# Layer-1 expert pairs: rows read in place by TensorE, side work in shorter pieces over all 48 pairs

## The chip, the cores and the metric

One Trainium2 chip, one of its cores. The metric is device time in microseconds of one execution. The engines are named as the profile names them: PE (TensorE, with PEld for its weight loads), DVE (VectorE), ACT (ScalarE), POOL (GpSimd), SP (SyncE, which here mainly issues transfers). A q behind a name means that engine's own queue.

## The reference

A network of two layers on 1024 tokens of width 256. Each layer adds to x an attention part multiplied by the silu of an expert part:

```python
for layer in (0, 1):
    xn = layernorm(x)
    x = x + attention[layer](xn) * silu(experts[layer](xn))
```

Layer 0 has softmax attention (16 heads of 128, RMS-normed queries and keys) and 32 experts of inner width 128 with a capacity limit. Layer 1 has gated linear attention (16 heads, then a norm per head, a gate, the product with Wo, a residual, an RMS norm and an MLP of width 704) and 64 experts of inner width 64 without a limit, 4 per token, beside two shared experts of inner width 256. The experts of layer 1:

```python
logits = flat @ router_w
topk_idx = top_k(logits + router_bias, 4)            # comb: softmax scores of these 4, normed, else 0
g = silu(einsum('nd,edf->nef', flat, wg))
u = einsum('nd,edf->nef', flat, wu)
routed = einsum('ne,nef,efd->nd', comb, g * u, wd)
shared = einsum('nsh,shd->nd', silu(flat @ swg) * (flat @ swu), swd)
```

## The kernel before

Numbers are kept as pairs of 16-bit tensors, a high and a low part, and each product is three matmuls (high by high, low by high, high by low). The program runs through layer 0's experts (to about 165 us), layer 0's attention (to 810), layer 1's linear attention (to 990), the **pair stage** (990 to 1140), and the MLP with the output (to 1201).

During layer 0's attention the weights of later stages are brought in, split and written back. Class SplitWeights does it chunk by chunk: SP loads a chunk with three transfers (L792, L793 for the expert weights, L800 for the rest), POOL waits for 48 counts (three transfers of 16) and splits it (L810 to L814), SP stores the parts to `split_gate_up`, `split_down`, `split_rest`.

Before the pair stage the tokens are sorted by expert into slots. `xTs` holds the sorted rows, transposed, high and low (4 blocks of 128 partitions by all slots). 64 experts and 32 windows for what runs over make 96 windows of 128 slots; two of them are a pair, which gives 48 pairs, q = 0 to 47. A table in DRAM gives each window's first slot, and the expert of an overflow window.

For each pair, class Blocks1 does this:

- SP loads the pair's weights into one of six buffers, when `y_ready` says that the pair six before is through.
- `copy_rows` (L1676) copies each window's 128x512 values out of `xTs` into `xw`, at an offset that a `value_load` (L1675) reads from the table: window 0 on POOL, window 1 on DVE, three pairs ahead, into four buffers.
- `gate_up` on PE (L1689) does 24 matmuls of 64 columns of weights, the two windows side by side in one bank (gate in columns 0 to 127, up behind it). It waits for weights, for both copies (`x_pool`, `x_dve`) and for `h_ready`, which says that the hidden values of the pair two before were made.
- `silu` on ACT (L1711) reads the gates; `hidden` on DVE multiplies (L1743), casts the high part (L1746) and subtracts to get the low part (L1748).
- `down` on PE (L1702, six matmuls), the output copy on ACT (L1721), the store to `block_outputs` (ACT's queue).

Beside it runs side work, hung on the pairs by their number in each engine's `side(q)`: the norm per head (DVE, q = 0, 1, 6, 9, 10, each step over all 128x2048 values at once: L2289 to L2302), the router's output slots and shares (Router1: `place_outputs`, `mix`, `share_out`, DVE, q = 11 to 20), the shared experts (Shared1: `gate_up` on PE every second pair from 0 to 14, then ACT, POOL; `down` from 25, L1595 to L1597), the turning of the gated heads (q = 16 to 19), the product with Wo (20 to 23, two tiles a pair), residual and second norm. Each engine's order is that of the program: on PE gate_up(q+2), down(q), side(q); on DVE hidden(q), copy_rows(q+3), side(q); on ACT silu(q+2), store(q-1), outputs(q), side(q); on POOL copy_rows(q) and the shared experts' hidden. Eight banks of PSUM: 0 to 3 for the pairs, 4 to 7 for all side work.

In the final block PE does 12 steps of the MLP (L2568 to L2570) and eight tiles of its down product (L2583 to L2585). POOL meanwhile gathers the pairs' outputs by token (L2525, 32 gathers). DVE's `take` (L2615) adds up four gathered rows per tile, all takes after the MLP's steps, and L2643, L2634, L2638 finish a tile.

## Time and profile before

| | |
|---|---|
| three runs | 1200.78, 1201.81, 1211.99 us; median 1201.81 |
| the profiled execution | 1202.97 us, of which the profile's span is 1201.2 |
| busy, share of the span | PE 87%, PEld 58%, DVE 72%, ACT 52%, POOL 50% |
| DMA | 165,424 packets, 119.89 MB, mean 100 GB/s |

Times in the trace are microseconds from the span's start. A busy PE is not a PE at its peak, since ends of matmuls are modelled; starts are the better measure there. In a view of waits each row says which engine and line waited for which, in total, how many times and the longest. In a timeline each row has the start, the length, engine, line, operation, output <- input, how many alike, and in brackets the idle time before it and what ended it.

### The profile page before, as it was taken

What the parts mean: (1) busy time and instruction counts of PE and PEld (TensorE: products, weight loads), DVE (VectorE), ACT (ScalarE), POOL (GpSimd) and SP (SyncE); (2) the same over time, 40 slices, a digit from 0 to 9 for tenths busy, and PEclk for the clock granted to TensorE, in tenths of its full rate; (3) what the DMA queues carried; (4) which work ended last, traced back from release to release, by engine and by line L of the source; (5) the groups of instructions that cost most, each with busy time, mean ns of one, the idle gap of its engine ahead of it and who ended that gap; (6) DMA issues with size and microseconds to landing.
All of it is one profiled execution on the core that took longest, in us unless ns stands there. A gap on an engine that the chain in (4) does not pass through costs nothing. (4 is left out here: it accounts for less than half of the span.)

```text
span 1201.2 us, 24513 instructions
## 1 busy us (share of the span) xinstructions
PE 1046.0 (87%) x8446; PEld 695.5 (58%) x8446; DVE 861.4 (72%) x1502; ACT 622.7 (52%) x1240; POOL 595.4 (50%) x449
## 2 busy tenths in 40 slices
PE   6776878999999999699999999989979768768696
PEld 4355666666666666466666666658724345356444
DVE  4968327778877887577787877874589947985648
ACT  3536137666666666466666666652431035435441
POOL 3540335577656775555586656534148105622173
PEclk9875799999999999899999999999989979989898
DMA  5135011676767553626745636452112245648832
GB/s 168 45 103 169 28 54 12 99 73 100 62 98 89 92 68 84 108 35 80 103 82 88 70 86 76 84 119 62 54 44 79 88 141 161 192 155 272 289 97 82
DMA packets 165424, 119.89 MB, mean 100 GB/s; under 512 B 30276, under 2 KB 158646, under 8 KB 165046
## 3 DMA queue, kind: packets, MB, share of 16 engines
q1 hardware_dynamic: 149430, 97.35, 42.6%
q10 hardware_dynamic: 12800, 12.58, 3.0%
q0 software_dynamic: 3072, 8.39, 2.1%
q8 instruction: 69, 1.13, 0.5%
q14 instruction: 53, 0.43, 0.2%
HBM read 81.90 MB, written 36.37 MB: 98 GB/s over the span
## 5 line engine op out<-in xcount | busy, mean ns | idle before, releaser
L1297 DVE TENSOR_REDUCE a_nmax<-psum 128x1 f32<-128x1024 f32 x128 | 156.0, 1219 | 88.5 <-PE psum L1145 68.7
L1303 DVE SCALAR_TENSOR_TENSOR a_pT<-psum,a_pT 128x512 f16<-128x512 f32 x256 | 164.6, 684 | 23.1 <-ACT a_pT L1240 18.4
L1240 ACT ACTIVATE a_pT<-psum 128x512 f16<-128x512 f32 x256 | 140.4, 604 | 23.7 <-PE psum L1156 12.2
L1058 POOL TENSOR_TENSOR a_rnorm<-a_ss,a_power 128x8 f32<-128x8 f32 x32 | 58.4, 1825 | 183.7 <-DVE a_ss L1273 183.7
L1232 ACT ACTIVATE a_ex<-psum,a_nmax 128x1024 f32<-128x1024 f32 x128 | 142.9, 1116 | 9.7 <-issue 9.2
L1156 PEld LDWEIGHTS psum<-ident,a_ex 128*128 128x128 f32 x1024 | 119.2, 141 | 27.3 <-DVE a_pT L1303 3.4
L1156 PE MATMUL psum<-ident,a_ex 128*128 128x128 f32 x1024 | 134.0, 273 | 0.1
L1127 PE MATMUL psum<-a_wh,xT_h 128*128 128x128 f16 (+1 forms) x512 | 115.8, 248 | 2.2 <-PEq L2696 2.0
L1128 PE MATMUL psum<-a_wl,xT_h 128*128 128x128 f16 (+1 forms) x512 | 115.8, 248 | 0.5 <-issue 0.4
L1129 PE MATMUL psum<-a_wh,xT_l 128*128 128x128 f16 (+1 forms) x512 | 115.7, 248 | 0.0
L1167 PE MATMUL psum<-a_pT,a_vh 128*128 128x512 f16 x256 | 98.2, 384 | 13.7 <-DVE a_of L976 12.7
L1168 PE MATMUL psum<-a_pT,a_vh 128*128 128x512 f16 x256 | 98.2, 384 | 0.0
L1169 PE MATMUL psum<-a_pT,a_vl 128*128 128x512 f16 x256 | 98.0, 383 | 0.0
L1209 ACT ACTIVATE sq<-psum 128x512 f32<-128x512 f32 x64 | 38.3, 599 | 99.7 <-PE psum L1129 99.7
L810 POOL TENSOR_TENSOR a_e_wh<-a_e_wf,a_lifts 128x768 f16<-128x768 f32 x47 | 69.0, 1468 | 34.1 <-DMA a_e_wf<-in_L_ffn_swd 15.8
L814 POOL TENSOR_TENSOR a_e_wh<-a_e_wf,a_e_wh 128x768 f16<-128x768 f32 x47 | 81.4, 1732 | 3.7
L1141 PE MATMUL psum<-a_qkTh 128*128 128x512 f16 x256 | 76.2, 379 | 2.7 <-issue 1.4
L1143 PE MATMUL psum<-a_qkTl,a_qkTh 128*128 128x512 f16 x256 | 76.1, 379 | 0.0
L1145 PE MATMUL psum<-a_qkTh,a_qkTl 128*128 128x512 f16 x256 | 76.1, 379 | 0.0
L1676 POOL COPY g_e_xw<-g_xTs 128x512 f16 x48 | 35.6, 741 | 74.6 <-PE psum L1689 54.4
L812 POOL TENSOR_TENSOR a_e_wf<-a_e_wf,a_lifts 128x768 f32<-128x768 f32 x47 | 69.0, 1468 | 3.7
L1216 ACT ACTIVATE a_qkTh<-psum,a_qk_scale 128x512 f16<-128x512 f32 x64 | 42.2, 685 | 53.1 <-PE psum L1114 53.1
(396 smaller groups left out, 2590.8 us busy)
## 6 DMA issues: line engine op xcount, KB each, us to landing
split_gate_up<-a_e_wh SPq DMA_DIRECT2D x64, 128.0 KB
a_rb<-row_scales SPq DMA_DIRECT2D x32, 256.0 KB, 4.1
g_e_gu<-split_gate_up SPq DMA_DIRECT2D x32, 256.0 KB, 3.2
block_outputs<-g_e_ym ACTq DMA_DIRECT2D x16, 512.0 KB, 4.2
split_rest<-a_e_wh SPq DMA_DIRECT2D x45, 128.0 KB
wf<-in_L_ffn_W_gate SPq DMA_DIRECT2D x32, 128.0 KB, 2.4
wf<-in_L_ffn_W_up SPq DMA_DIRECT2D x32, 128.0 KB, 2.5
wf<-in_L_ffn_W_down SPq DMA_DIRECT2D x32, 128.0 KB, 3.0
```

The costliest lines, as they stand in the source:

```text
L814: pool.tensor_tensor(low, whole, high, ALU.subtract).then_inc(self.ready, 1)
L1127: pe.matmul(dst, xh, wh, start=(c == 0), stop=False)
L1128: pe.matmul(dst, xh, wl, start=False, stop=False)
L1129: last = pe.matmul(dst, xl, wh, start=False, stop=(c == DC - 1))
L1156: last = pe.transpose(out[:, k * P:(k + 1) * P], ex[m % 2][:, (4 * h + k) * P:(4 * h + k + 1) * P], ident[:, :])
L1167: pe.matmul(out, vh[:, k, :], ph, start=(k == 0), stop=False)
L1168: pe.matmul(out, vh[:, k, :], pl, start=False, stop=False)
L1169: last = pe.matmul(out, vl[:, k, :], ph, start=False, stop=(k == KT - 1))
L1232: act.activation(ex[m % 2][:, :], score_banks(m), ACT.Exp, bias=nmax[:, m % 2:m % 2 + 1], accum_out=total[g][:, k:k + 1]).then_inc(exp_rea ...
L1240: act.activation(pT[g][:, 0, 4 * h:4 * h + 4, (m % 4) * P:(m % 4 + 1) * P], bank_of(r, unit).rearrange("p (k q) -> p k q", k=4), ACT.Copy, ...
L1297: dve.tensor_reduce(nmax[:, k:k + 1], score_banks(m), AX.X, ALU.max, negate=True).then_inc(max_ready, 1)
L1303: dve.scalar_tensor_tensor(low, bank_of(r, unit).rearrange("p (k q) -> p k q", k=4), PROB, high, ALU.mult, ALU.subtract).then_inc(low_done, 1)
```

## The change

It changes five things.

1. `copy_rows` goes, on DVE and POOL, with `xw`. In its place `rows_at` reads both offsets of a pair into registers of PE, three pairs ahead, and gate_up's matmuls read `xTs` at that offset. On PE the order is gate_up(q+2), rows_at(q+3), down(q), side(q); six loads stand ahead of the first gate_up.
2. gate_up has 12 matmuls instead of 24: the weights of a window are laid out gate and up side by side, 128 columns. So the two windows lie side by side in columns, gates in partitions 0 to 63 and ups in 64 to 127; silu covers 64 partitions by 256 columns, and hidden's product is two instructions of 64x128.
3. For that layout SplitWeights loads each chunk with five transfers (the expert weights in runs of 256 bytes, where 512 were), and POOL waits for five.
4. The side work is spread anew: the shared experts' gate_up every third pair, in two banks; the turned, product and normed tiles use two banks (6 and 7) instead of four; the head norm is done in halves of 128x1024; the router's steps and the residual are one piece a pair. The shares end at q = 29 instead of 20.
5. In the final block five of the eight takes are done inside the MLP's steps, after steps 4, 6, 8, 10 and 11.

The diff, cut:

```diff
@@ -730,6 +730,7 @@
...
+    LOADS = 5
...
@@ -787,24 +789,22 @@
...
-            gu = self.wf[b][:, 0:2 * self.GU].rearrange("p (e j x) -> p e j x", e=2, j=2)
+            gu = self.wf[b][:, 0:2 * self.GU].rearrange("p (e c j f) -> p e c j f", e=2, c=DC, j=2)
...
-                sp.dma_start(gu[:, :, i, :], src[two, :, :].rearrange("e (p c) f -> p e (c f)", p=P)).then_inc(self.loaded[b], 16)
+                for e in range(2):
+                    sp.dma_start(gu[:, e, :, i, :], src[two.start + e, :, :].rearrange("(p c) f -> p c f", p=P)).then_inc(self.loaded[b], 16)
...
@@ -1549,11 +1555,11 @@
...
-        if k >= 2:
-            pe.wait_ge(self.up_done, k - 1)
+        if k:
+            pe.wait_ge(self.up_done, k)
...
-            out = self.psum[:, 4 + 2 * half + j, :]
+            out = self.psum[:, 4 + j, :]
...
@@ -1655,40 +1665,34 @@
...
-    def copy_rows(self, engine, q, e, done):
-
-        if q >= self.ROWS:
-            engine.wait_ge(self.gu_ready, q - self.ROWS + 1)
-        window = 2 * self.order[q] + e
-        off = engine.value_load(self.table[0:1, window:window + 1], min_val=0, max_val=SLOTS1)
-        engine.tensor_copy(self.xw[q % self.ROWS][:, e, :, :], self.xTs[:, :, bass.ds(off, P)]).then_inc(done, 1)
+    def rows_at(self, pe, q):
+
+        self.at[q] = [pe.value_load(self.table[0:1, 2 * self.order[q] + e:2 * self.order[q] + e + 1], min_val=0, max_val=SLOTS1)
+                      for e in range(2)]
...
-        b, x, out = q % self.WEIGHTS, q % self.ROWS, self.gate_bank(q)
+        b, out, at = q % self.WEIGHTS, self.gate_bank(q), self.at[q]
...
-        pe.wait_ge(self.x_pool, q + 1)
-        pe.wait_ge(self.x_dve, q + 1)
...
-        for j in range(2):
+        for e in range(2):
...
-                    for e in range(2):
-                        last = pe.matmul(out[self.rows_of(e), j * P:(j + 1) * P], self.gu[b][:, e, high_low, j, c, :],
-                                         self.xw[x][:, e, x_part * DC + c, :], start=(c == 0 and part == 0),
-                                         stop=(c == DC - 1 and part == 2))
+                    last = pe.matmul(out[:, e * P:(e + 1) * P], self.gu[b][:, e, high_low, c, :],
+                                     self.xTs[:, x_part * DC + c, bass.ds(at[e], P)], start=(c == 0 and part == 0),
+                                     stop=(c == DC - 1 and part == 2))
...
@@ -1708,7 +1712,7 @@
...
-        act.activation(self.sg[k][:, :], self.gate_bank(q)[:, 0:P], ACT.Silu, scale=1.0 / WSCALE).then_inc(self.silu_ready, 1)
+        act.activation(self.sg[k][F1:2 * F1, :], self.gate_bank(q)[0:F1, 0:2 * P], ACT.Silu, scale=1.0 / WSCALE).then_inc(self.silu_ready, 1)
...
@@ -1740,8 +1744,11 @@
...
-        dve.scalar_tensor_tensor(self.hf[k][:, :], self.gate_bank(q)[:, P:2 * P], 1.0 / WSCALE, self.sg[k][:, :],
-                                 ALU.mult, ALU.mult).then_inc(self.h_ready, 1)
+        for e in range(2):
+            cols = slice(e * P, (e + 1) * P)
+            last = dve.scalar_tensor_tensor(self.hf[k][self.rows_of(e), :], self.gate_bank(q)[F1:2 * F1, cols], 1.0 / WSCALE,
+                                            self.sg[k][F1:2 * F1, cols], ALU.mult, ALU.mult)
+        last.then_inc(self.h_ready, 1)
...
@@ -2236,10 +2243,10 @@
...
-    TURN_OUT, PRODUCT, DOWN, TURN2, AHEAD = 16, 20, 25, 36, 3
+    GATE_EVERY, TURN_OUT, PRODUCT, DOWN, TURN2, AHEAD = 3, 13, 17, 26, 34, 2
...
@@ -2248,6 +2255,9 @@
...
+    def spare(n):
+        return psum[:, 6 + n % 2, 0:D]
...
@@ -2279,58 +2289,62 @@
...
+            def head_norm(step, half):
+                tiles, heads = slice(half * NT // 2, (half + 1) * NT // 2), slice(half * NT * GH // 2, (half + 1) * NT * GH // 2)
+                part, squares = oh[:, heads, :], big[:, heads, :]
...
+                    chain(dve.reduce_sum(mean[:, heads], part, AX.X))
...
+                    dve.tensor_tensor(part, part, bcast(mean[:, heads], 2, GV), ALU.subtract).then_inc(centred, 1)
...
+                    dve.tensor_tensor(o[:, tiles, :], o[:, tiles, :], silu_g[:, tiles, :], ALU.mult).then_inc(og_ready, 1)
...
-                    dve.tensor_tensor(o[:, :, :], o[:, :, :], silu_g[:, :, :], ALU.mult).then_inc(og_ready, 1)
...
-                    router.place_outputs(dve, chain, equal[:, :, :], q - 11)
...
-                    router.mix(dve, chain, q - 15)
...
-                    router.share_out(dve, chain, equal[:, :, :], share, q - 17)
...
+                if PRODUCT + AHEAD <= q < PRODUCT + AHEAD + NT:
+                    add_residual(q - PRODUCT - AHEAD)
...
+                if q < 4:
+                    head_norm(q // 2, q % 2)
+                elif 6 <= q < 12:
+                    head_norm(2 + (q - 6) // 2, q % 2)
+                elif 12 <= q < 18:
+                    router.place_outputs(dve, chain, equal[:, :, :], q - 12)
+                elif 18 <= q < 22:
+                    router.mix(dve, chain, q - 18)
+                elif 22 <= q < 22 + 2 * K1:
+                    router.share_out(dve, chain, equal[:, :, :], share, (q - 22) // 2, q % 2)
...
-            wait_sorted(dve)
-            for q in range(3):
-                blocks.copy_rows(dve, q, 1, blocks.x_dve)
...
-                if q + 3 < PAIRS:
-                    blocks.copy_rows(dve, q + 3, 1, blocks.x_dve)
...
@@ -2358,15 +2372,13 @@
...
-            wait_sorted(pool)
...
-                blocks.copy_rows(pool, q, 0, blocks.x_pool)
-                k, odd = (q - 6) // 2, q % 2
+                k, after = (q - 5) // GATE_EVERY, (q - 5) % GATE_EVERY
...
-                    if odd:
+                    if after == 0:
+                        shared.hidden(pool, k)
+                    elif after == 2:
...
-                    else:
-                        shared.hidden(pool, k)
...
@@ -2456,66 +2470,66 @@
...
-                    pe.wait_ge(evac, n - 3)
...
+                    pe.wait_ge(evac, n - 1)
...
-                    pe.wait_ge(s_done, n - 3)
...
+                    pe.wait_ge(s_done, n - 1)
...
-                if q % 2 == 0 and q // 2 < SHARED_HALVES:
+                if q % GATE_EVERY == 0 and q // GATE_EVERY < SHARED_HALVES:
...
+                    shared.gate_up(pe, q // GATE_EVERY)
...
-                    shared.gate_up(pe, q // 2)
...
+            wait_sorted(pe)
+            for q in range(3):
+                blocks.rows_at(pe, q)
...
+                if q + 3 < PAIRS:
+                    blocks.rows_at(pe, q + 3)
...
@@ -2606,6 +2620,8 @@
...
+            TAKES = (4, 6, 8, 10, 11)
...
@@ -2625,6 +2641,8 @@
...
+                if s in TAKES:
+                    take(TAKES.index(s))
...
@@ -2638,7 +2656,8 @@
...
-                take(n)
+                if n + len(TAKES) < NT:
+                    take(n + len(TAKES))
...
```

PE's order before, one pair (pair 4's gate_up, pair 2's down; `e1_xw` are the copied rows, `e1_gu` and `e1_dn` the weights, `e1_hh` and `e1_hl` the hidden parts, `c1_o` the count of a weight buffer; in brackets the semaphores that an instruction waits for):

```order
L1689 MATMUL psum<-g_e1_xw0_10354,g_e1_gu4_10346 64x128 [waits e1_xv,e1_h,e1_xp,c1_o]
L1689 MATMUL psum<-g_e1_xw0_10354,g_e1_gu4_10346 64x128 x23
L1702 MATMUL psum<-g_e1_dn2_10350,g_e1_hh2_10366 128x256 [waits e1_yd,e1_hl]
L1702 MATMUL psum<-g_e1_dn2_10350,g_e1_hh2_10366 128x256 x3
L1702 MATMUL psum<-g_e1_dn2_10350,g_e1_hl2_10369 128x256 x2
```

The same place on PE now, the beginning of gate_up and then its end with the loads behind it (an ISA row is a register operation on PE's queue):

```order
L1693 ISA [waits e1_h,c1_o]
L1693 MATMUL psum<-g_xTs_10407,g_e1_gu4_10446 128x128
L1693 ISA
L1693 MATMUL psum<-g_xTs_10407,g_e1_gu4_10446 128x128 x2
L1693 ISA
L1693 MATMUL psum<-g_xTs_10407,g_e1_gu4_10446 128x128
L1693 ISA
L1693 MATMUL psum<-g_xTs_10407,g_e1_gu4_10446 128x128 x2
```

```order
L1682 TENSOR_LOAD g_r1_table_10330
L1682 ISA x2
L1682 TENSOR_LOAD g_r1_table_10330
L1682 ISA x2
L1706 MATMUL psum<-g_e1_dn2_10450,g_e1_hh2_10462 128x256 [waits e1_yd,e1_hl]
L1706 MATMUL psum<-g_e1_dn2_10450,g_e1_hh2_10462 128x256 x3
L1706 MATMUL psum<-g_e1_dn2_10450,g_e1_hl2_10465 128x256 x2
```

The waits for the copies (`e1_xp`, `e1_xv`) are gone, the others stand on a register operation instead of a matmul; the offset loads stand between gate_up and down.

DVE's order before, around the last steps of the head norm (`g_std` is the deviation per head, `g_silu_g` the gate, `g_r1_table` the table of offsets):

```order
L1743 SCALAR_TENSOR_TENSOR g_e1_hf1_10362<-psum,g_e1_sg1_10359 128x128 [waits e1_y,e1_si,x_loaded2]
L1746 CAST g_e1_hh1_10365<-g_e1_hf1_10362 128x128 [waits e1_h]
L1748 TENSOR_TENSOR g_e1_hl1_10368<-g_e1_hf1_10362,g_e1_hh1_10365 128x128 [waits e1_hh]
L1675 TENSOR_LOAD g_r1_table_10230 [waits e1_gu]
L1675 ISA x2
L1676 ISA
L1676 COPY g_e1_xw1_10355<-g_xTs_10307 128x512
L2302 TENSOR_TENSOR g_o_10302<-g_o_10302,g_silu_g_10301 128x2048
L1743 SCALAR_TENSOR_TENSOR g_e1_hf2_10363<-psum,g_e1_sg2_10360 128x128 [waits e1_y,e1_si]
```

The same place on DVE now:

```order
L2314 TENSOR_TENSOR g_o_10402<-g_o_10402,g_std_10338 128x1024
L1749 SCALAR_TENSOR_TENSOR g_e1_hf1_10458<-psum,g_e1_sg1_10455 64x128 [waits e1_y,e1_si,x_loaded2]
L1749 SCALAR_TENSOR_TENSOR g_e1_hf1_10458<-psum,g_e1_sg1_10455 64x128
L1753 CAST g_e1_hh1_10461<-g_e1_hf1_10458 128x128 [waits e1_h]
L1755 TENSOR_TENSOR g_e1_hl1_10464<-g_e1_hf1_10458,g_e1_hh1_10461 128x128 [waits e1_hh]
L2316 TENSOR_TENSOR g_o_10402<-g_o_10402,g_silu_g_10401 128x1024
L1749 SCALAR_TENSOR_TENSOR g_e1_hf2_10459<-psum,g_e1_sg2_10456 64x128 [waits e1_y,e1_si]
L1749 SCALAR_TENSOR_TENSOR g_e1_hf2_10459<-psum,g_e1_sg2_10456 64x128
L1753 CAST g_e1_hh2_10462<-g_e1_hf2_10459 128x128 [waits e1_h]
L1755 TENSOR_TENSOR g_e1_hl2_10465<-g_e1_hf2_10459,g_e1_hh2_10462 128x128 [waits e1_hh]
L2316 TENSOR_TENSOR g_o_10402<-g_o_10402,g_silu_g_10401 128x1024
```

A pair has one more product and no load and copy; the step over 2048 values is two steps over 1024, with a whole hidden between them.

## Rows read from the trace of the kernel before

**Rows 1.** Busy us (instructions) of PE, PEld, DVE, ACT, POOL by window; clock; DMA share; GB/s.

```profile
996.00:1085.40 89.40, 67.31 (x896) 41.29 (x894) 75.00 (x154) 40.93 (x91) 40.37 (x43) 0.94 0.56 179
1085.40:1103.40 18.00, 17.27 (x266) 13.10 (x266) 8.44 (x28) 12.01 (x34) 4.42 (x7) 1.00 0.87 267
1103.40:1139.00 35.60, 25.77 (x461) 17.57 (x460) 23.68 (x82) 18.20 (x50) 6.35 (x10) 0.90 0.91 289
```

**Rows 2.** Waits, 991 to 1140 us: us in total, times, longest.

```profile
PE psum L1689 <- DVE g_e_hf L1743: 14.8, 11, 2.8
...
PEld psum L1689 <- DMA g_e_dn<-split_down: 10.5, 9, 2.1
```

**Rows 3.** Timeline, ACT, output copies of pairs 0, 25, 31, 47: start, us, engine, line.

```profile
996.14 0.60 ACT L1721 ACTIVATE g_e_ym<-psum 128x512 f32<-128x512 f32 x1 [0.16 <-PE psum L1702]
...
1085.38 0.59 ACT L1721 ACTIVATE g_e_ym<-psum 128x512 f32<-128x512 f32 x1
...
1103.36 0.59 ACT L1721 ACTIVATE g_e_ym<-psum 128x512 f32<-128x512 f32 x1
...
1139.05 0.60 ACT L1721 ACTIVATE g_e_yx<-psum 128x512 f32<-128x512 f32 x1 [0.69 <-PE psum L1702]
```

**Rows 4.** Timeline, PE, one pair behind its gate_up: start, us.

```profile
1090.19 0.86 PE L1689 MATMUL psum<-g_e_xw,g_e_gu 128*64 128x128 f16 x24
1090.98 0.39 PE L1702 MATMUL psum<-g_e_dn,g_e_hh 64*128 64x256 f16 x4
...
1091.41 0.28 PE L1595 MATMUL psum<-g_s_w,g_s_hh 128*128 128x256 f16 x1
```

**Rows 5.** One line's instructions (POOL's offset loads): duration ns min/median/max.

```profile
L1675 POOLq TENSOR_LOAD <-g_r_table x48: 283/294/878, 990.4 to 1128.0; - x48
```

**Rows 6.** Timeline, DVE, a hidden and the copy behind it.

```profile
1067.87 0.29 DVE L1743 SCALAR_TENSOR_TENSOR g_e_hf<-psum,g_e_sg 128x128 f32<-128x128 f32 x1
1068.19 0.23 DVE L1746 CAST g_e_hh<-g_e_hf 128x128 f16<-128x128 f32 x1
1068.45 0.29 DVE L1748 TENSOR_TENSOR g_e_hl<-g_e_hf,g_e_hh 128x128 f16<-128x128 f32 x1
1069.18 0.29 DVE L1676 COPY g_e_xw<-g_xTs 128x512 f16 x1 [0.43 <-PE psum L1689]
```

**Rows 7.** Timeline, PE, a layer-0 expert, whose matmuls read through a register.

```profile
81.34 0.21 PE L501 MATMUL psum<-xg_h,wh 128*128 x1
81.45 0.19 PE L502 MATMUL psum<-xg_l,wh 128*128 x1
81.47 0.20 PE L503 MATMUL psum<-xg_h,wl 128*128 x1
...
81.94 0.20 PE L513 MATMUL psum<-e_hh,wh 128*128 128x40 f16 x1
```

**Rows 8.** Groups of instructions, DVE, first window: busy us, mean ns, idle before.

```profile
L1676 DVE COPY g_e_xw<-g_xTs 128x512 f16 x30 | 14.4, 481 | 11.3 <-issue 5.5 <-PE psum L1689 5.1
L1748 DVE TENSOR_TENSOR g_e_hl<-g_e_hf,g_e_hh 128x128 f16<-128x128 f32 x27 | 14.2, 528 | 0.9
...
L2302 DVE TENSOR_TENSOR g_o<-g_o,g_silu_g 128x2048 f32<-128x2048 f32 x1 | 3.4, 3351 | 0.0
```

**Rows 9.** The tail: the gathers (ns, landing in us), then DVE's last timeline rows.

```profile
L2525 POOL DMA_INDIRECT g_yg<-block_outputs,g_r_oslot x32: 952/957/1128, 1142.7 to 1182.3; - x32
...
DMA to landing us min/median/max: 2.7/2.7/3.3
...
1194.29 2.04 DVE L2615 SCALAR_TENSOR_TENSOR g_mix<-g_yg,g_share,g_mix 128x256 f32<-128x256 f32 x4
...
1198.16 0.42 DVE L2638 TENSOR_TENSOR x<-x,g_m_prod 128x256 f32<-128x256 f32 x1
```

**Rows 10.** Attention, 166 to 790 us: packets of a queue; one SP issue.

```profile
q1 hardware_dynamic: 97021, 48.95, 55.9%
...
498.73 3.80 SPq L792 DMA_DIRECT2D a_e_wf<-in_L_ffn_wg  x1
```

More of the change, by code:

```diff
@@ L1526, with share_out @@
+    def share_out(self, dve, chain, equal, share, k, part):
+        key, prob = self.out_key[:, :, :], self.prob[:, :, :]
+        if part == 0:
+            chain(dve.tensor_tensor(equal, key, bcast(self.best_out[:, :, k], 2, E1), ALU.is_equal))
+            chain(dve.tensor_tensor(equal, equal, prob, ALU.mult))
+        else:
+            chain(dve.reduce_sum(share[:, :, k], equal, AX.X))
 class Shared1:
@@ L1601, in down_done @@
         act.wait_ge(self.y_ready, n + 1)
-        act.activation(out[:, n, :], self.psum[:, 4 + n % 4, 0:D], ACT.Copy, scale=1.0 / WSCALE).then_inc(self.y_done, 1)
+        act.activation(out[:, n, :], self.down_slot(n), ACT.Copy, scale=1.0 / WSCALE).then_inc(self.y_done, 1)
 class Blocks1:
@@ L2506, in side @@
                     if q == TURN2:
-                        pe.wait_ge(shared.y_done, NT)
+                        pe.wait_ge(s_done, NT)
                     turn_normed(q - TURN2)
```

189 lines of the change are left out of this document (91 added, 98 removed).

## The prediction

> **What bounds the kernel now.** The time splits at the profile's stages; the change touches three of them: the pair stage (990 to 1140 us), the tail behind it, and the attention stage, in which the weights are split for later. I read first the busy times by window [rows 1]. In the first window, pairs 0 to 24, DVE is busy 75.0 of 89.4 us (84%), PE 67.3, the DMA engines 56%. In the second PE is busy 17.3 of 18.0 us. In the third no engine is full (PE 25.8 of 35.6) but the DMA engines stand at 91%. So there are three bounds, one after the other, and not one for all 48 pairs.
>
> The next view is the start of each pair's output copy on ACT [rows 3]: pair 0 at 996.14, pair 25 at 1085.38, pair 31 at 1103.36, pair 47 at 1139.05. That is 89.24 us for 25 intervals (3.57 each), 18.0 for 6 (3.0) and 35.7 for 16 (2.23). The even stretch the change wants is visible here: the first 25 pairs cost 1.3 us more each than the last 16.
>
> Third, the waits [rows 2]: in gate_up PE waits 14.8 us for DVE's hidden and 10.5 for weights. Behind the first stand DVE's long pieces: one of 3.35 us [rows 8] lies between two hiddens, and the pair behind it cannot start.
>
> **The change part by part, DVE.** It loses 48 copies. In the first window 30 of them are busy 14.4 us, 0.48 each [rows 8], where an undisturbed one takes 0.29, and ahead of it 0.43 us pass until the offset is there [rows 6]. hidden's subtraction is drawn out too: mean 0.528 [rows 8] against 0.29 undisturbed [rows 6]. POOL's copies run at the same time; that these two stretch each other is my reading, and POOL's copies go as well. I take two thirds of the stretch as gone.
> hidden becomes two products of 64 rows. A product of half the rows has no row here; it is bounded by nothing below and 0.29 above [rows 6], and I take 0.29, as its columns are as many. Hidden is then 0.29+0.29+0.23+0.29 = 1.10 us (the cast from [rows 6]). Of the 75.0 us, hidden takes 27 x (0.29+0.29+0.53) and some: about 29.7; copies 14.4; that leaves 30.9 us of side work, 1.24 per pair. After: 1.10 + 1.24 + gaps (six instructions, about 0.03 each, as between the rows of [rows 6]: 0.2) + the last third of the stretch (some 0.1) = **2.64 us per pair on DVE**. The longest piece falls from 3.35 to about 1.7 us, so PE's 14.8 us of waits shrink to little; late next is DVE's own sum.
>
> **PE.** gate_up goes from 24 to 12 matmuls of twice the width of weights, which takes the same array time (24 starts in 0.79 us [rows 4]). But it now reads through a register: eight register operations among the 12 matmuls. The layer-0 experts do this already [rows 7]: their 12 matmuls of 40 columns, four with a register operation ahead, take 0.60 us from 81.34 to 81.94; a start behind such an operation comes 0.11 later than the one before (81.34 to 81.45), another 0.02. A step so adds up to 0.09. I take the array's 0.79 and a third of eight such steps, since most of a step passes under the matmul ahead, three times as long here as there: 1.05 us. Bounds: 0.79 if the queue hides all, 1.5 if each step adds its whole 0.09.
> Then two offset loads per pair, on PE's own queue. No such load stands on PE in this trace. The nearest row is POOL's [rows 5]: median 0.29, at most 0.88. From a load to its use more passes, as register operations follow: on DVE [rows 6] between 0.43 us (from the end of the subtraction ahead of it to the copy) and 0.73 (from that subtraction's start). I take the middle, 0.58 each, 1.16 a pair. Bounds: nothing, if PE's queue holds enough matmuls to work meanwhile; 2 x 0.88 = 1.76 where DMA traffic stretches every load.
> down takes 0.43 [rows 4]; side matmuls already queued run under the loads. So **PE's sequencer needs 1.05 + 1.16 + 0.2 to 0.43 = 2.4 to 2.6 us per pair**, just under DVE's.
> The Trainium skill (Advanced Engine Details and Errata, Sequencer and Instruction Queues) says that further engine instructions can be read and queued while a control instruction executes; by that the loads would run beside the matmuls, which is rival A below. No run here shows it for a load on PE.
>
> **The sum.** Pairs 0 to 25: 25 x 2.7 (DVE 2.64, the two engines not quite in step) + 3 for the turned tiles, which have two banks instead of four and wait for ACT tile by tile = 70.5, against 89.2: **-18.7**. Bounds: 61 (DVE alone, all stretch gone) to 84 (3.2 each). Pairs 25 to 31: PE sets the pace here now with 3.0; part of its side work (the products) starts and ends earlier in the new order, the shared expert's stays, and the loads come in: 6 x 2.7 = 16.2: **-1.8**. The last 16: no copies to lose on the path, PE gets its loads (until pair 44), DMA is near full; 2.23 becomes 2.35: 37.6, **+1.9** (0 to +5).
> Start: six loads ahead of the first gate_up, 6 x 0.6 = 3.6 us, where the first copies took some 1.7: **+1.9** (0 to +3).
> Tail: 20 of the 32 gather products [rows 9] move into the MLP's steps, whose DVE waits for ACT anyway. The end is then set by the gathers, of which the last is issued at 1182.3 and lands 2.7 later [rows 9]; one take of 2.04 and six tiles of three instructions, 0.42 each and a little between, 1.33, end at about 1195.1 to 1195.8, against 1198.58 now: **-2.8** (-1.5 to -7).
> Attention: 32 chunks of weights are loaded by five transfers instead of three, in runs of 256 bytes where 512 were. That is 16,384 packets more. A packet takes 57.5 ns of one of 16 engines (55.9% of 624 us x 16 over 97,021 packets [rows 10]), so the share would rise by 9 points if a smaller packet takes as long: below full, hidden under attention's own work. **+1** (-1 to +10).
> Silu goes over 256 columns instead of 128; it stays below the 0.60 us that ACT takes for 512 [rows 3], and ACT, busy 40.9 of 89.4 us [rows 1], hides it.
> Total -18.7 - 1.8 + 1.9 + 1.9 - 2.8 + 1 = -18.5 on the profiled 1202.97: 1184.5. That execution lies 1.2 us above the median of the three runs, 1201.81; on the median's scale I predict **1184**.
>
> **The rivals.**
> A, the offset loads are hidden behind PE's queue, and DVE sets the pace alone: 25 x 2.57 = 64.3 (-25.0), six at 2.4 (-3.6), the last 16 as before, other terms as above (+0.1): -28.5, **1174**. For it: PE is idle a quarter of the first window. Against it: the register operations now carry gate_up's waits, and behind a wait nothing is queued.
> B, the other side: the loads hold PE's sequencer, and PE is the bound in all pairs. Were each load to take 0.9 us or more from start to use (where the largest load alone takes 0.88 [rows 5]), a pair costs 1.05 + 1.9 + 0.43 = 3.4. With 44 pairs at x, three without loads at 2.2, the three old stretches 142.9 and the other terms +3.1, counting 3 for the turned tiles, the kernel gains as long as x is below 3.0; at 3.4 it loses 17: **1219**. For it: the last 16 pairs now run at 2.23 and a load sits in each; DMA at 91% stretches it there. Against it: the median rows.
> The Trainium skill (DMA: Bandwidth & Descriptors, Latency and other measured facts) gives a floor of about 600 ns for such a load; by it a pair's two loads cost 1.2, and the sum would move by 0.04 us a pair, 2 us in all.
> C, the DMA engines become the bound. Their full-time equivalent over the 47 intervals is 0.56 x 89.4 + 0.87 x 18 + 0.91 x 35.6 = 98 us, 2.1 per pair, so even pairs at 2.7 load them to 77%. If waits for weights begin there, and pairs settle at 3.1 (-8.7 in the first 25, +0.6 in six) and 2.45 at the end (+3.5), with +0.1 else: -4.5, **1197**. For it: PE already waits 10.5 us for weights [rows 2].
> D, as the sum, but attention loses by the small loads. There an SP issue can be held up, for 3.8 us in one place [rows 10]; two or three such hold-ups more, and DVE's wait for its row scales behind it, costs about 10 us: **1193**.
> The Trainium skill (DMA: Bandwidth & Descriptors, Specifications) asks for at least 512 bytes a transfer for full rate; the change goes to half of that in 32 chunks, and by this rule attention would lose what D says, if the loads are on its path. The row on packets above lets the same be hidden.
>
> **How the numbers follow.** About 1% is what a measurement here tells from no change: 1190 to 1214. Chances: the sum (1178 to 1191) 0.47; A 0.13; B 0.13; C 0.17; D 0.10. The likeliest is the sum, 1184. Leaving out the outer half of B and the lowest part of A, the range is 1172 to 1208. Faster by over 1%: A, nine tenths of the sum, a little of C and D: 0.58. Slower by over 1%: B above x = 3.3, 0.12. The rest, 0.30, is no change.
>
> **What would show it.** Of the pairs: ACT's output copies 2.6 to 2.8 us apart in the first 25 and 2.3 to 2.4 in the last ones; DVE over 90% busy in between; PE's wait for hidden near nothing. Of the loads: TENSOR_LOAD rows on PE's queue of about 0.3, and between gate_up's last matmul and down's first about 1.2 where PE has nothing queued; if matmuls run through that time, A; if the gap is near 2, B. gate_up from first to last start 1.05. Of contention: the subtraction in hidden at 0.29 to 0.36 instead of 0.53. Of DMA: PE's waits for weights over 25 us, C. Of attention: its last pass ends as late as now, within 2 us. The forecast is wrong if the first 25 pairs stay above 3.2, or if the gap over the loads grows with the DMA share.

## The result and the profile after

The changed kernel is slower by half a per cent: 42 runs of each, medians 1212.55 us against 1205.38, ratio 1.0049 with a 95% interval of 1.0035 to 1.0063. The ratio is that of the means, 1211.57 to 1205.63 us, two executions of the changed kernel in a slower state (about 1221 us) left out. The forecast was 1184, faster by 1.5%, with a range of 1172 to 1208; on its scale, whose median before is 1201.81, the ratio makes 1207.7. So the sign was forecast wrong, and not only the size. The profiled execution's span is 1210.6 us against 1201.2, 9.4 us longer, and the accounts below are made on that pair. Below, ratios are always to the kernel before on the same chip, since the level differs between sessions by up to 1%.

The windows of the pair stage after, cut at the output copies of pairs 0, 25, 31 and 47 (columns as in [rows 1]):

```profile
1000.00:1088.80 88.80, 69.25 (x597) 43.38 (x596) 62.39 (x151) 45.60 (x100) 20.98 (x16) 0.90 0.59 184
1088.80:1109.00 20.20, 17.12 (x182) 13.27 (x180) 10.80 (x33) 10.50 (x24) 0.00 (x0) 0.92 0.77 241
1109.00:1151.40 42.40, 29.81 (x305) 21.52 (x302) 23.77 (x85) 20.05 (x51) 0.00 (x0) 0.80 0.75 232
```

DVE's busy time in the first window fell from 75.0 to 62.4 us, and POOL's from 40.4 to 21.0, as the copies went. The window is as long as it was: 88.8 us for 89.2. PE is now the busiest engine of all three windows, with a lower granted clock in each (0.90 for 0.94, 0.92 for 1.00, 0.80 for 0.90). The output copies on ACT, answering to [rows 3]:

```profile
999.99 0.60 ACT L1725 ACTIVATE g_e_ym<-psum 128x512 f32<-128x512 f32 x1 [0.90 <-PE psum L1706]
...
1088.80 0.60 ACT L1725 ACTIVATE g_e_ym<-psum 128x512 f32<-128x512 f32 x1 [0.80 <-PE psum L1706]
...
1108.99 0.60 ACT L1725 ACTIVATE g_e_ym<-psum 128x512 f32<-128x512 f32 x1
...
1151.36 0.60 ACT L1725 ACTIVATE g_e_yx<-psum 128x512 f32<-128x512 f32 x1 [0.69 <-PE psum L1706]
```

So 25 intervals take 88.81 us (3.55 each; 2.8 forecast, with the turned tiles), the next six 20.19 (3.37, against 3.0 before), the last 16 take 42.37 (2.65, against 2.23). By stretch:

| stretch | before | after | difference | forecast |
|---|---|---|---|---|
| up to the last turned rows (ends 990.18, 989.91) | 990.2 | 989.9 | -0.3 | +1 |
| from there to pair 0's output copy | 6.0 | 10.1 | +4.1 | +1.9 |
| pairs 0 to 25 | 89.2 | 88.8 | -0.4 | -18.7 |
| pairs 25 to 31 | 18.0 | 20.2 | +2.2 | -1.8 |
| pairs 31 to 47 | 35.7 | 42.4 | +6.7 | +1.9 |
| from there to the span's end | 62.2 | 59.2 | -3.0 | -2.8 |

Where PE's time goes is seen in a late stretch in which the array has side work. PE's timeline, answering to [rows 4]:

```profile
1106.10 0.84 PE L1693 MATMUL psum<-g_xTs,g_e_gu 128*128 x12
1107.14 0.40 PE L1706 MATMUL psum<-g_e_dn,g_e_hh 64*128 64x256 f16 x4 [0.20 <-issue]
1107.36 0.29 PE L1706 MATMUL psum<-g_e_dn,g_e_hl 64*128 64x256 f16 x2
1107.58 0.28 PE L1605 MATMUL psum<-g_s_w,g_s_hh 128*128 128x256 f16 x1
...
1108.79 0.27 PE L1607 MATMUL psum<-g_s_w,g_s_hh 128*128 128x256 f16 x1
1108.90 0.84 PE L1693 MATMUL psum<-g_xTs,g_e_gu 128*128 x12
1110.02 0.39 PE L1706 MATMUL psum<-g_e_dn,g_e_hh 64*128 64x256 f16 x4 [0.28 <-issue]
```

From one down to the next, 1107.14 to 1110.02, 2.88 us pass. The array is given 6 matmuls of down (0.44), 12 of side work (1.3) and 12 of gate_up (0.67), 2.4 us in sum. PE's own queue in the same stretch, by line, with the first and the last start of each operation:

```profile
L1693 PEldq FUSED_REGOPS  x8: 42/46/51, 1107.6 to 1108.5; - x8
...
L1682 PEldq TENSOR_LOAD <-g_r_table x2: 296/297/298, 1108.6 to 1109.3; - x2
L1682 PEldq FUSED_REGOPS  x2: 151/151/151, 1109.0 to 1109.6; - x2
L1682 PEldq SEQ_ASSERT  x2: 18/18/18, 1109.2 to 1109.8; - x2
```

The eight register operations run from 1107.6 to 1108.5, the first load starts at 1108.6, the second at 1109.3, each followed by a register operation and an assertion, and down comes at 1110.02. So the queue needs 1.0 us for the register operations and 1.3 for the two loads; the rest of the 2.88 goes with down and the side work, which are sent off ahead of 1107.6. That is more than the array's sum. The array is not idle for long: gate_up's matmuls, queued ahead of the loads, run from 1108.90 for 0.84 us while the loads pass, and 0.28 us stay empty ahead of down. I call this theory S: PE's queue paces the pairs. The rival W: the new side schedule paces the first 25 pairs, since two banks and shorter distances make PE, ACT and DVE wait for each other.

### The profile page after: what moved, and what is told of

Same layout as the page of the kernel before. It is cut to its first block and busy times, and to the rows that moved or that the text cites. A ratio compares the mean times of both kernels' runs of the same rounds, so it can differ in the third digit from the quotient of the medians.

```text
span 1210.6 us, 23661 instructions
## 1 busy us (share of the span) xinstructions
PE 1053.0 (87%) x7870; PEld 702.5 (58%) x7870; DVE 853.9 (71%) x1509; ACT 627.0 (52%) x1241; POOL 562.9 (47%) x401
## 5 line engine op out<-in xcount | busy, mean ns | idle before, releaser
L1297 DVE TENSOR_REDUCE a_nmax<-psum 128x1 f32<-128x1024 f32 x128 | 156.0, 1219 | 80.2 <-PE psum L1145 77.9
L1240 ACT ACTIVATE a_pT<-psum 128x512 f16<-128x512 f32 x256 | 140.3, 603 | 15.2 <-PE psum L1156 11.7
L810 POOL TENSOR_TENSOR a_e_wh<-a_e_wf,a_lifts 128x768 f16<-128x768 f32 x47 | 68.9, 1466 | 38.9 <-DMA a_e_wf<-in_L_ffn_swd 16.7
L2539 POOL DMA_INDIRECT g_yg<-block_outputs,g_r_oslot x32 | 31.6, 987 | 76.2 <-DMA block_outputs<-g_e_yx 66.8
## 6 DMA issues: line engine op xcount, KB each, us to landing
split_gate_up<-a_e_wh SPq DMA_DIRECT2D x64, 128.0 KB
split_rest<-a_e_wh SPq DMA_DIRECT2D x45, 128.0 KB
wf<-in_L_ffn_W_gate SPq DMA_DIRECT2D x32, 128.0 KB, 2.4
wf<-in_L_ffn_W_up SPq DMA_DIRECT2D x32, 128.0 KB, 2.5
wf<-in_L_ffn_W_down SPq DMA_DIRECT2D x32, 128.0 KB, 2.9
```

Of the source, the lines that this page charges most:

```text
L1240: act.activation(pT[g][:, 0, 4 * h:4 * h + 4, (m % 4) * P:(m % 4 + 1) * P], bank_of(r, unit).rearrange("p (k q) -> p k q", k=4), ACT.Copy, ...
L1297: dve.tensor_reduce(nmax[:, k:k + 1], score_banks(m), AX.X, ALU.max, negate=True).then_inc(max_ready, 1)
```

## The experiments

The stretches of all runs, read as above (start: from the last turned rows to pair 0's output copy; the others between output copies), in us. A row's stretches are those of one trace. In the run with the takes alone, whose pairs are those of before, they lie up to 2.3 us from before's, so smaller differences between rows say little. The trace of the two loads without assertions is of an execution of 1206.07 us, where that run's median is 1198.65.

| kernel | ratio | 95% interval | start | 0 to 25 | 25 to 31 | 31 to 47 | to the end |
|---|---|---|---|---|---|---|---|
| before | 1 | | 6.0 | 89.2 | 18.0 | 35.7 | 62.2 |
| after | 1.0049 | 1.0035 to 1.0063 | 10.1 | 88.8 | 20.2 | 42.4 | 59.2 |
| fixed offsets, no register work | 0.9819 | 0.9774 to 0.9864 | 4.6 | 73.9 | 16.7 | 39.0 | 60.2 |
| registers, two loads in all | 0.9857 | 0.9816 to 0.9898 | 6.2 | 73.9 | 16.8 | 39.3 | 59.5 |
| reads in place alone | 1.0005 | 0.9976 to 1.0035 | 10.1 | 84.2 | 20.6 | 40.8 | 65.6 |
| side schedule alone | 1.0003 | 0.9981 to 1.0026 | 6.9 | 87.1 | 19.2 | 38.6 | 63.8 |
| takes alone | 0.9973 | 0.9950 to 0.9997 | 6.4 | 89.9 | 18.0 | 38.0 | 60.5 |
| fixed offsets, old schedule and tail | 0.9911 | 0.9881 to 0.9941 | 5.1 | 79.3 | 16.8 | 37.0 | 64.3 |
| one load a pair, no assertions | 0.9896 | 0.9862 to 0.9931 | 7.3 | 78.7 | 18.4 | 40.0 | 59.5 |
| two loads, no assertions | 0.9902 | 0.9869 to 0.9936 | 7.7 | 81.8 | 17.1 | 43.2 | 59.2 |
| loads behind the side work | 0.9983 | 0.9955 to 1.0011 | 8.9 | 85.3 | 18.0 | 43.8 | 59.5 |
| copies put back | 1.0065 | 1.0031 to 1.0099 | 6.9 | 92.0 | 21.0 | 41.1 | 60.7 |
| loads doubled | 1.0585 | 1.0553 to 1.0616 | 15.2 | 128.0 | 25.3 | 59.3 | 60.3 |
| one load, behind side work, early start | 0.9859 | 0.9829 to 0.9890 | 5.3 | 79.9 | 17.5 | 41.3 | 59.9 |

**Fixed offsets.** No load, no register operation:

```diff
-        self.at[q] = [pe.value_load(self.table[0:1, 2 * self.order[q] + e:2 * self.order[q] + e + 1], min_val=0, max_val=SLOTS1)
-                      for e in range(2)]
+        self.at[q] = [40 * (2 * self.order[q] + e) for e in range(2)]
```

> The changed kernel, with the offsets of the windows as fixed numbers: no offset load and no register operation on PE (it reads other rows of the sorted table, so its sums are other ones). Theory S, PE's own queue paces the pairs (8 register operations, 1.03 us, and two loads, 1.29, of 2.72 us a pair in the trace after): the start loses 4 us, the last 22 intervals fall from 2.84 to about 2.2 each (-14), and the first 25 from 3.55 to about 3.0 (-14): some 1180. Theory W, the first 25 pairs are paced by the new side schedule (two banks, shorter distances between engines), not by register work: only start and late pairs gain, -18, some 1194, with the first 25 still at 3.4 or more.

The first 25 intervals take 73.9 us (2.96 each), the start 4.6. That is what S says, and not W: the same side schedule in the same banks is 15 us faster there without the register work. The windows:

```profile
988.60:1062.50 73.90, 61.16 (x595) 39.58 (x594) 63.51 (x151) 45.65 (x99) 20.93 (x16) 1.00 0.68 217
1062.50:1079.20 16.70, 14.25 (x170) 11.15 (x171) 11.78 (x37) 10.51 (x23) 0.17 (x1) 1.00 0.78 250
1079.20:1118.20 39.00, 28.31 (x316) 19.86 (x314) 23.73 (x85) 20.06 (x50) 0.00 (x0) 0.90 0.86 278
```

The last 22 came out longer than S had them: 16.7 us for six (2.78 each) and 39.0 for 16 (2.44), for 2.2 each, a gain of 6.9 us against the change where S had 14. In the last 16 the DMA engines are at 86%, and PE waits there for weights:

```profile
PE psum L1692 <- DMA g_e_dn<-split_down: 8.5, 8, 3.0
```

The late pairs with twelve side matmuls show the array's own pace, 2.52 us from down to down, for the 2.88 above:

```profile
1069.24 0.39 PE L1705 MATMUL psum<-g_e_dn,g_e_hh 64*128 64x256 f16 x4
...
1071.76 0.39 PE L1705 MATMUL psum<-g_e_dn,g_e_hh 64*128 64x256 f16 x4
```

**Registers without the loads.** The register operations stay, the loads go:

```diff
+        if q == 0:
+            self.both = [pe.value_load(self.table[0:1, e:e + 1], min_val=0, max_val=SLOTS1) for e in range(2)]
+        self.at[q] = self.both
```

> The changed kernel with the two offsets loaded once, and those registers used for all pairs: the register operations among the matmuls stay, 94 of the 96 loads go (it reads the first two windows' rows for all pairs). Theory S with the loads as the larger part: nearly what fixed numbers give, within 5 us, since PE's queue then needs 1.4 us a pair. If the register operations hold the array up by themselves, less than half of that gain. Theory W: again only start and late pairs gain, 1195.

Stretch by stretch this is the run with fixed offsets, but for the start. So the 1.0 us of register operations is covered once the loads are gone, and the loads carry most of the price: the ratio goes from 0.9819 without either to 0.9857 with the register operations and to 1.0049 with the loads.

**One part of the change alone.** Reads in place on the old schedule (points 1 to 3 of the change; all side work and the tail as before; the diff is against the change):

```diff
-    GATE_EVERY, TURN_OUT, PRODUCT, DOWN, TURN2, AHEAD = 3, 13, 17, 26, 34, 2
+    TURN_OUT, PRODUCT, DOWN, TURN2, AHEAD = 16, 20, 25, 36, 3
...
                 if q + 2 < PAIRS:
                     blocks.gate_up(pe, q + 2)
                 if q + 3 < PAIRS:
                     blocks.rows_at(pe, q + 3)
```

> The kernel before with the reads in place alone (offsets in PE's registers, 12 matmuls, split product, new layout and its five loads), the side work and the tail as before. Theory S: late pairs at 2.84 as after, start +4, the first 25 no faster than 3.5: 1213 to 1220. Theory W: the old schedule keeps the engines apart, and DVE is rid of its copies: the first 25 fall to about 3.0, and the kernel ends near 1200 or below.

The side schedule on the old copies (point 4 alone, against the kernel before):

```diff
-    TURN_OUT, PRODUCT, DOWN, TURN2, AHEAD = 16, 20, 25, 36, 3
+    GATE_EVERY, TURN_OUT, PRODUCT, DOWN, TURN2, AHEAD = 3, 13, 17, 26, 34, 2
...
                 blocks.hidden(dve, q)
                 if q + 3 < PAIRS:
                     blocks.copy_rows(dve, q + 3, 1, blocks.x_dve)
                 side(q)
```

> The kernel before with the new side schedule alone (pieces, two banks, every third pair); copies, layout and tail as before. Theory S: the spread does what it is meant to when PE has no register work: the first 25 pairs fall below 3.3, 1190 to 1197. Theory W: the first 25 stay at 3.5 or more in spite of the shorter pieces, 1202 to 1210.

The takes alone (point 5, against the kernel before):

```diff
+            TAKES = (4, 6, 8, 10, 11)
...
+                if s in TAKES:
+                    take(TAKES.index(s))
...
-                take(n)
+                if n + len(TAKES) < NT:
+                    take(n + len(TAKES))
```

> The kernel before with the five takes moved into the MLP's steps alone. By the trace after, the stretch from the last pair's output copy to the end is 59.2 us against 62.2: 3 us of gain, ratio 0.9975. Rival, the gain there came from the pairs' later end (gathers and stores drained differently): no change.

Reads alone: late pairs nearly as slow as after, start 10.1, both as S says; but the first 25 fell to 84.2 (3.37 each), further than S had it, and the total is that of before, where S had a loss of 12 to 19 us. The schedule alone moved nothing outside its interval, with 3.48 us a pair in the first 25, where S had it below 3.3 and a gain: that expectation failed, and with the copies left in the spread buys nothing. So neither part alone does what S says. The takes gave 0.0027, about the 3 us of the trace. By these three alone the whole would be at 0.998, and it is at 1.005: the parts do not add up. The missing corner is the run of the reads alone, at fixed offsets (the diff is against the reads alone):

```diff
-        self.at[q] = [pe.value_load(self.table[0:1, 2 * self.order[q] + e:2 * self.order[q] + e + 1], min_val=0, max_val=SLOTS1)
-                      for e in range(2)]
+        self.at[q] = [40 * (2 * self.order[q] + e) for e in range(2)]
```

> The kernel before with the reads in place alone, at fixed offsets (no load and no register operation on PE; it reads other rows of the sorted table): the old side schedule without PE's loads, to be set beside the new schedule at fixed offsets (first 25 intervals 73.9 us, ratio 0.982). If the spread side work is worth what it is meant to once PE's queue is free, the old schedule's long DVE pieces show here: first 25 at 79 us or more, ratio 0.988 to 0.994. Rival, the spread is worth nothing and the gain at fixed offsets is that of the copies alone: first 25 at 72 to 76, ratio 0.983 to 0.986 (the tail's 0.003 is not in it).

The first 25 intervals now stand in a square: old schedule 79.3 without loads and register work, 84.2 with them; new schedule 73.9 without, 88.8 with. The spread is worth 5.4 us when PE's queue is free and costs 4.6 when it is not. PE's register work costs 4.9 us on the old schedule and 14.9 on the new one. The ratios, each to the kernel before on its own chip, say the same: 0.9911 and 1.0005 on the old schedule; 0.9819 and 1.0049 on the new one, of which the takes are 0.0027.

The traces show what covers it on the old schedule. PE's waits in the first 25 intervals, first old schedule at fixed offsets, then old schedule with loads, then new schedule at fixed offsets:

```profile
PE psum L1682 <- DVE g_e_hf L1738: 13.1, 10, 2.2
```

```profile
PE psum L1696 <- issue: 10.3, 10, 1.7
...
PE psum L1683 <- DVE g_e_hf L1739: 2.1, 3, 1.0
```

```profile
PE psum L1692 <- DVE g_e_hf L1748: 4.0, 4, 1.4
```

With DVE's long pieces PE waits 13.1 us for the hidden values anyway. With the loads that wait is 2.1, and 10.3 us ahead of down stand in its place. On the new schedule there are 4.0 us of it to take (0.5 are left after, row in the next section).

**The loads' price.** One load for both offsets, and no assertion behind it:

```diff
+        w = 2 * self.order[q]
+        _, self.at[q] = self.nc.values_load_multi_w_load_instructions(
+            self.table[0:1, w:w + 2], engines=[mybir.EngineType.PE], min_val=0, max_val=SLOTS1,
+            skip_runtime_bounds_check_because="the table holds slots made from counts")
```

> The changed kernel with one load per pair that brings both offsets, and without the two register operations of the range assertion behind each value. By the trace after, load to next instruction is 0.36 us without them and 0.64 with: a pair's loads cost PE's queue 0.36 instead of 1.29, the pair 1.8 instead of 2.72. Theory S (time of PE's queue counts, whatever the instruction): within 5 us of the runs without loads, 1183 to 1188. Rival, a load as such drains or stalls PE (its trip under DMA traffic, up to 1.29 us, counts and not the number of instructions): half of the gain, some 1196.

Two loads, each of one offset, without the assertions:

```diff
+        self.at[q] = [self.nc.values_load_multi_w_load_instructions(
+            self.table[0:1, w + e:w + e + 1], engines=[mybir.EngineType.PE], min_val=0, max_val=SLOTS1,
+            skip_runtime_bounds_check_because="the table holds slots made from counts")[1][0] for e in range(2)]
```

> Two loads per pair as in the change, but without the assertion's operations: 2 x 0.36 instead of 1.29. Theory S: 0.57 us a pair less on PE's queue, in the 45 pairs 12 to 20 us of gain where PE's queue is the bound: 1188 to 1194. Rival (the loads' own trips are the cost): under 6 us of gain, 1202 or more.

Both are faster than before by 1%, and the same within their intervals. The expectation for one load was too good, for a load of two values takes longer. The lines of the loads, first of the kernel with one load a pair, then of the one with two (ns, least, median, most):

```profile
L1684 PEldq TENSOR_LOAD <-g_r_table x48: 532/543/2579, 989.9 to 1128.7; - x48
```

```profile
L1684 PEldq TENSOR_LOAD <-g_r_table x96: 295/304/1450, 995.7 to 1139.0; - x96
```

0.54 us for two values at once, 0.30 for one; so a pair costs about 0.6 or 0.7 either way, against 1.29 with assertions. What was dropped in both is the two operations behind each value. The run with one load lies between S and its rival, the one with two where S had it in total. But its last 16 pairs stayed at 43.2 us, for 42.4 after, which S does not give: there down's wait behind its own queue fell from 10.2 to 3.2 us, and a wait of 5.9 for DVE's hidden values came in. Why those came late is not known.

**Place and number.** The same two loads behind the pair's side work:

```diff
                 if q + 2 < PAIRS:
                     blocks.gate_up(pe, q + 2)
-                if q + 3 < PAIRS:
-                    blocks.rows_at(pe, q + 3)
                 blocks.down(pe, q)
                 side(q)
+                if q + 3 < PAIRS:
+                    blocks.rows_at(pe, q + 3)
```

> The changed kernel with both loads moved behind the pair's side work, instead of between gate_up and down; their number and assertions as in the change. Theory S: late pairs stay at 2.8, as the queue's time per pair is the same; down comes out earlier, and loads run under queued side matmuls in the first 25: 3 to 8 us of gain, 1199 to 1204. Rival, the place is the fault (down and so the output copy wait behind the loads): late pairs fall to 2.4 too, 1190.

0.9983 for 1.0049: a gain of some 8 us. Late pairs stay slow (43.8), as S has it. Each offset loaded twice:

```diff
+        for _ in range(2):
+            self.at[q] = [pe.value_load(self.table[0:1, 2 * self.order[q] + e:2 * self.order[q] + e + 1], min_val=0, max_val=SLOTS1)
+                          for e in range(2)]
```

> The changed kernel with each offset loaded twice: 1.29 us more on PE's queue a pair. Theory S: the queue's 2.72 become 4.0; late pairs go from 2.84 to about 4.1 (13 x 1.3 = 17), the six before them likewise (8), the start 4, and the first 25 by two thirds of it (20): 50 us slower than the change, ratio 1.045. Rival, loads run beside the array's work and only a part shows: 15 to 25 us slower, 1.02.

0.0536 slower than the change, 64 us, even more than S's 50. The windows show a second price (the last but two columns are the granted clock):

```profile
998.50:1126.50 128.00, 82.70 (x598) 49.01 (x597) 61.36 (x153) 45.63 (x100) 20.03 (x16) 0.76 0.40 129
...
1151.80:1211.00 59.20, 36.73 (x316) 26.39 (x313) 23.75 (x85) 20.01 (x50) 0.00 (x0) 0.62 0.53 165
```

The first 25 intervals are 39 us longer than after, where the second pair of loads is 25 x 1.29 = 32, while the clock fell from 0.90 to 0.76, and in the last 16 from 0.80 to 0.62.

**Copies put back.** All of the change but the reads in place:

```diff
+    WEIGHTS, ROWS, HIDDEN = 6, 3, 3
...
+        pe.wait_ge(self.x_pool, q + 1)
+        pe.wait_ge(self.x_dve, q + 1)
...
-                                     self.xTs[:, x_part * DC + c, bass.ds(at[e], P)], start=(c == 0 and part == 0),
+                                     self.xw[x][:, e, x_part * DC + c, :], start=(c == 0 and part == 0),
```

> The changed kernel with the copies on POOL and DVE put back (three buffers instead of four) and PE reading them at fixed addresses: all of the change but the reads in place. Theory S: PE's queue is free, DVE has 1.1 of hidden, 0.7 of load and copy, 1.2 of side work and the stretch of POOL's copies, about 3.3 us a pair in the first 25, 2.4 in the last; the tail's 3 us stay: ratio 0.993 to 0.999. Rival: the split product and the wide silu cost as much as the reads: 1.004 or more.

This expectation failed: 1.0065, slower than before, with DVE at 77.9 us of 92.0 in the first 25. The split product (0.29 us more a pair), three buffers instead of four and the layout are in it together, and which of them costs how much was not separated. It says that the reads in place are needed for the rest of the change to pay.

**A version that beats both.** One load a pair, behind the side work, and the first three pairs' loads ahead of the last turned rows:

```diff
+                if n == NT - 1:
+                    pe.wait_ge(router.table_loaded, 16)
+                    for q in range(3):
+                        blocks.rows_at(pe, q)
                 turn_rows(2 * n)
```

> The changed kernel with one load per pair without assertions, placed behind the pair's side work, and the first three pairs' loads put ahead of the last block of turned rows, while PE waits for it. Theory S (PE's queue): the run with one load gave a ratio of 0.990; the start gains 2 to 3 us more, the place behind the side work 2 to 4: 0.984 to 0.987. Rival (what is left is set by DVE and DMA): 0.989 to 0.991, as with one load.

0.9859, 1184.96 us beside 1201.62: faster than before by 1.4%, as S had it. The start is back at 5.3 us. That the place behind the side work adds to one load is not shown: from the last turned rows to the end this trace takes 203.9 us, and the one with one load a pair 203.9 too, and the intervals of the two ratios overlap.

## Why the prediction was wrong

- **First 25 pairs, "25 x 2.7": the step that failed.** 88.8 us were measured for 70.5 forecast, 3.55 a pair. DVE's side of it held: the half products take 0.294 us (0.29 taken), the subtraction 0.325 (0.29 to 0.36 foreseen), DVE's busy time is 2.5 us a pair (2.64 foreseen, with gaps). gate_up took 0.84 us of the array (1108.90 above) where 1.05 was taken. The lines, answering to [rows 8]:

```profile
L1749 DVE SCALAR_TENSOR_TENSOR g_e_hf<-psum,g_e_sg 64x128 f32<-64x128 f32 x50 | 14.7, 294 | 15.8 <-ACT g_e_sg L1715 11.2 <-PE psum L1706 3.5
...
L1755 DVE TENSOR_TENSOR g_e_hl<-g_e_hf,g_e_hh 128x128 f16<-128x128 f32 x26 | 8.4, 325 | 0.9
```

What failed is PE's sequencer "just under DVE's" with 2.4 to 2.6 us, a sum with no term for the side matmuls, since they were to run under the loads. They do where a pair has the shared experts' twelve: down to down 3.81 us, and 3.80 at fixed offsets. A pair without them has nothing queued, and takes 2.54 where it takes 1.54 at fixed offsets. First after, then at fixed offsets:

```profile
999.45 0.40 PE L1706 MATMUL psum<-g_e_dn,g_e_hh 64*128 64x256 f16 x4 [0.77 <-issue]
...
1003.26 0.39 PE L1706 MATMUL psum<-g_e_dn,g_e_hh 64*128 64x256 f16 x4
...
1020.99 0.40 PE L1706 MATMUL psum<-g_e_dn,g_e_hh 64*128 64x256 f16 x4 [0.26 <-ACT g_e_ym L1725]
...
1023.53 0.40 PE L1706 MATMUL psum<-g_e_dn,g_e_hh 64*128 64x256 f16 x4 [1.13 <-issue]
```

```profile
988.10 0.39 PE L1705 MATMUL psum<-g_e_dn,g_e_hh 64*128 64x256 f16 x4
...
991.90 0.39 PE L1705 MATMUL psum<-g_e_dn,g_e_hh 64*128 64x256 f16 x4
...
1008.80 0.39 PE L1705 MATMUL psum<-g_e_dn,g_e_hh 64*128 64x256 f16 x4 [1.81 <-ACT g_e_ym L1724]
...
1010.34 0.39 PE L1705 MATMUL psum<-g_e_dn,g_e_hh 64*128 64x256 f16 x4 [0.26 <-ACT g_e_ym L1724]
```

The loads with what follows cost 1.29, not 1.16, and down waited behind them: PE's longest wait in the pair stage that ends by no other engine is now the one ahead of down, 22.1 us:

```profile
PE psum L1706 <- issue: 22.1, 25, 1.9
...
PE psum L1693 <- DVE g_e_hf L1749: 0.5, 1, 0.5
```

Without register work the same schedule takes 73.9 us, near the forecast's 70.5; the other 14.9, 0.6 us a pair, are the loads', in part by way of the clock (last section).
- **The last 22 pairs.** "2.23 becomes 2.35" and "6 x 2.7" were too low: 2.65 and 3.37. The six give back 3.5 us at fixed offsets (20.2 to 16.7), more than the 2.2 they lost, so theirs is rival B's mechanism, at 2.88 us in the pair shown instead of its 3.4. The last 16 lost 6.7 us and give back 3.4 (42.4 to 39.0). The other 3.3 stay open; the run with the takes alone, with the pairs of before, has 38.0 for 35.7, so part may be scatter. B's chance of 0.13 was too small, with its own row in hand: 13 of the last 16 pairs carry loads and had run at 2.23.
- **Start.** +4.1 for +1.9: six loads at 0.7 where 0.6 was taken, 4.3 us from the first load (990.2) to the first matmul of gate_up at 994.5, where before 2.0 passed from the last turned rows to it. That makes 2.5 of the 4.1; the rest comes behind it, where two more loads stand between the third gate_up and the first down. The run with early loads took it back.
- **Tail.** -3.0 for -2.8, and the takes alone gave 0.0027: right. The last DVE row is 1207.49 + 0.43, 56.6 us behind the last pair's output copy; before it was 59.5 [rows 3, 9].
- **Attention.** +1 forecast, nothing seen beyond the scatter: the last turned rows end at 980 to 995 us over the fourteen traces, and where both layouts ran on one chip, the old lies among the new (984.6 against 981.8 to 984.9; on another chip 991.6 against 989.7 to 995.5). The packets, answering to [rows 10]:

```profile
q1 hardware_dynamic: 117274, 48.95, 61.5%
```

20,253 more packets, where 16,384 were forecast, and 61.5% for 55.9%: the share rose by 5.6 points where 9 were estimated. By these rows an added packet cost some 28 ns, an estimate, where 57.5 were taken. Rival D's 10 us did not come. The Trainium skill (DMA: Bandwidth & Descriptors, Specifications) wants at least 512 bytes a transfer for full rate; half of that cost DMA time here, but no time of the kernel that these traces show.
- **Sums.** On the median's scale the sum makes 1183.3 and not 1184, and rival A 1173.3 and not 1174, which changes nothing above.
- **Rivals A and C.** A fell: the loads are hidden only where matmuls are queued ahead of them. The trace shows that those do run on (side matmuls from 1107.58 to 1108.79 above, while the register operations pass, and gate_up's behind them, while the loads pass), but down, behind the loads, starts when they are through (1110.02). By the Trainium skill (Advanced Engine Details and Errata, Sequencer and Instruction Queues) other engine instructions can be read and queued while a control instruction runs; for what stands behind these loads the trace does not bear it out. C did not come about in the first 25, where the DMA share is 59%. At fixed offsets, waits for weights stand in the last 16 (8.5 us, above), as they did before.
- **The floor of a load.** The Trainium skill (DMA: Bandwidth & Descriptors, Latency and other measured facts) has about 600 ns. With the assertion 0.64 us pass here from one load to the next, but the instruction itself takes 0.30, below that floor, and the measurement decides. What it reads is the kernel's copy of the table in the core's own memory, not the one in DRAM.

## What to carry to other kernels

Work moved to an engine has to be priced on that engine's queue, with every operation behind it (here a load, a register operation, an assertion, and the register operations of the readers), and set beside what the array is given in the same time. Moving a copy into the reader pays only if the reader's queue has the room; where it hasn't, drop the operations around the load and move loads ahead of the stage where the engine waits anyway; behind queued work two loads cost less too, though for one load that was not shown. A schedule made even takes away the idle time that hid such work, so two parts that cost nothing alone can cost something together: measure the square of both.
